# Attention units written out on every engine, and the scores of a quarter ahead of its geometry

### What is the reference?

```python
def _L0_xattn_ref(queries, keys, values, boxes, Wq, bq, Wk, bk, Wv, bv, Wo, bo, Wg, bg):   # H = 16 heads, D_K = 64
    emb = box_relational_embedding(boxes)      # sin and cos of 100 * log(distance or size ratio) * 2 frequencies
    g = jax.nn.relu(jnp.einsum('bnmd,hd->bhnm', emb, Wg) + bg[None, :, None, None])
    q = (queries @ Wq.T + bq).reshape(b, nq, H, D_K).transpose(0, 2, 1, 3)      # k and v alike
    a = jnp.einsum('bhqd,bhkd->bhqk', q, k) / jnp.sqrt(jnp.float32(D_K))
    mn = jax.nn.softmax(jnp.log(jnp.clip(g, 1e-06, None)) + a, axis=-1)
    out = jnp.einsum('bhqk,bhkd->bqhd', mn, v).reshape(b, nq, H * D_V)
    return out @ Wo.T + bo
...
x = x + jnp.tanh(g_xattn[0]) * _L0_xattn_ref(_layernorm(x, axis=-1), ctx_1024, ctx_1024, fside_BxSx4_0, ...)
```

### What was edited?

Every unit of every engine is written out (no hardware loop is left in the attention, and the semaphore increments that accompanied waits on register values are gone), and TensorE issues the scores of a quarter ahead of its geometry and values; the tail's piece stays last.

```diff
-            def exists(self):
-                return not isinstance(self.b, int) or 0 <= self.b < B
+            def exists(self):
+                return 0 <= self.b < B
...
-        def every_unit(eng, step):
-
-            for half in range(2):
-                for w in range(NB):
-                    step(Unit(0, half, w))
-            with eng.Fori(1, B - 1) as b:
-                for half in range(2):
-                    for w in range(NB):
-                        step(Unit(b, half, w))
-            for half in range(2):
-                for w in range(NB):
-                    step(Unit(B - 1, half, w))
+        def every_unit(step):
+
+            for b in range(B):
+                for half in range(2):
+                    for w in range(NB):
+                        step(Unit(b, half, w))
...
                 for c in range(GC):
+
+                    if nxt.exists():
+                        scores(nxt, c)
                     geometry(u, c)
                     if before.exists():
                         values(before, c)
-                    if nxt.exists():
-                        scores(nxt, c)
```

Removed beside each wait on a register value, on SyncE, GpSimd and VectorE (nine places):

```diff
-                pool.sem_inc(relay, 1)
```

More of the change, by code:

```diff
@@ L670, in attend @@
         pro_in, pro_pool, pro_dve, pro_act, pro_pe = (sem(n) for n in ("pro_in", "pro_pool", "pro_dve", "pro_act", "pro_pe"))
-        x_in, raw_in, relay = (sem(n) for n in ("x_in", "raw_in", "relay"))
+        x_in, raw_in = sem("x_in"), sem("raw_in")
         q_in, k_in, v_in, z_in, c_in, y_in = ([sem(f"{n}{i}") for i in range(2)] for n in ("q_in", "k_in", "v_in", "z_in", "c_in", "y_in"))
@@ L725, in after @@
                 wait(sp, s, value)
-                if not isinstance(value, int):
-                    sp.sem_inc(relay, 1)
             sp.dma_start(wo_sb[:], wo.rearrange("(j p) d -> p j d", p=P)).then_inc(pro_in, 16)
@@ L824, in step @@
                     load_rows(u.r - 1)
-            every_unit(sp, step)
+            every_unit(step)
             store_rows(final.r - 1)
@@ L908, in step @@
                     add_bias(u.r - 1)
-            every_unit(pool, step)
+            every_unit(step)
             gather_sums(final.r)
@@ L962, in step @@
                     exponential(nxt, 2)
-            every_unit(act, step)
+            every_unit(step)
         @block.vector
@@ L1042, in tally_up @@
                     dve.wait_ge(tallied, u.r * TALLIED + ((u.w - 2) * QUADS + (q + 1)))
-                dve.sem_inc(relay, 1)
                 at, p = prob[2 * u.half][:, 4 * q:4 * q + 4, :], prob[u.p][:, 4 * q:4 * q + 4, :]
@@ L1099, in step @@
                     clip(third)
-            every_unit(dve, step)
+            every_unit(step)
             for q in range(QUADS):
@@ L1231, in step @@
                         broadcast(r, c)
-            every_unit(pe, step)
+            every_unit(step)
             for q in range(QUADS):
```

### What does the profiler show before the change?

The page is one execution under the profiler, slowest core; times in us unless marked ns, Lnnn a source line. Parts: engine busy times, 40 slices in busy tenths (PEclk is TensorE's granted clock), DMA queues, the critical chain, the costliest instruction groups (busy, mean ns, idle before and its releaser), DMA issues. The chain is left out here.

```text
span 2463.8 us, 49155 instructions
## 1 busy us (share of the span) xinstructions
PE 2168.2 (88%) x16782; PEld 1615.0 (66%) x16782; DVE 1928.1 (78%) x2720; ACT 1306.3 (53%) x1503; POOL 966.2 (39%) x959
## 2 busy tenths in 40 slices
PE   2599999966999999999999999998499299999997
PEld 2356555545666666666666666666277299999997
DVE  6478777755988888788888878898265379999997
ACT  3233333317766666566675656673055266666663
POOL 2122222212333333233333223341136367777777
PEclk8799999988999999999999999999699699999998
DMA  5333333345666666556666656663301577878773
GB/s 147 92 146 129 137 144 138 129 140 143 165 157 163 148 162 158 142 149 153 150 165 156 157 130 156 161 157 86 104 32 69 161 222 219 221 220 221 214 221 94
DMA packets 372102, 373.18 MB, mean 151 GB/s; under 512 B 75771, under 2 KB 335611, under 8 KB 371899
## 3 DMA queue, kind: packets, MB, share of 16 engines
q1 hardware_dynamic: 345080, 350.49, 50.3%
q0 software_dynamic: 22624, 20.26, 4.6%
q10 hardware_dynamic: 4224, 0.07, 0.1%
HBM read 221.23 MB, written 83.40 MB: 124 GB/s over the span
## 5 line engine op out<-in xcount | busy, mean ns | idle before, releaser
L934 ACT ACTIVATE att_prob<-att_ps_s 128x1024 f32<-128x1024 f32 x256 | 256.3, 1024 | 358.4 <-DVE att_prob L1045 283.2
L1023 DVE SCALAR_TENSOR_TENSOR att_prob<-att_ps_g,att_prob 128x512 f32<-128x512 f32 x512 | 328.5, 682 | 99.3 <-PE att_ps_g L1158 96.5
L470 DVE TENSOR_REDUCE prj_top<-prj_ps_s 128x2 f32<-128x1024 f32 x256 | 301.0, 1217 | 96.5 <-PE prj_ps_s L582 96.5
L863 POOL TENSOR_TENSOR att_dist<-att_cm,centre 128x256 f32<-128x256 f32 x128 | 88.7, 713 | 633.2 <-DVE att_turn L1010 395.2
L1172 PE MATMUL att_ps_v<-att_prob,att_v 128*64 128x256 f32 x2048 | 284.5, 400 | 4.1 <-DVE att_acc L1032 4.1
L1158 PEld LDWEIGHTS att_ps_g<-att_wide,att_raw 64*128 64x128 f32 x4096 | 272.4, 190 | 14.3
L1158 PE MATMUL att_ps_g<-att_wide,att_raw 64*128 64x128 f32 x4096 | 273.5, 274 | 0.0
L1138 PE MATMUL att_ps_s<-att_q,att_k 64*128 64x256 f32 x2048 | 266.9, 380 | 0.0
L1045 DVE TENSOR_TENSOR att_prob<-att_prob 128x1024 f32<-128x1024 f32 x192 | 244.3, 1273 | 0.0
L1822 ACT ACTIVATE ex_hid<-ex_ps_h,ex_b 128x256 f32<-128x256 f32 x312 | 148.4, 476 | 170.9 <-PE ex_ps_h L1890 155.0
L1138 PEld LDWEIGHTS att_ps_s<-att_q,att_k 64*128 64x128 f32 x2048 | 197.9, 190 | 25.0
(11 more groups left out here) (270 smaller groups left out, 4948.9 us busy)
## 6 DMA issues: line engine op xcount, KB each, us to landing
ex_w<-in_w SPq DMA_DIRECT2D x78, 1024.0 KB, 5.7
att_raw<-att_feat SPq DMA_DIRECT2D x512, 128.0 KB, 3.3
att_k<-k_rows SPq DMA_DIRECT2D x64, 512.0 KB, 6.5
att_v<-v_rows SPq DMA_DIRECT2D x64, 512.0 KB, 5.4
q_rows<-prj_q_full SPq DMA_DIRECT2D x32, 512.0 KB, 2.7
k_rows<-prj_k_full SPq DMA_DIRECT2D x32, 512.0 KB, 3.5
v_rows<-prj_v_full SPq DMA_DIRECT2D x32, 512.0 KB, 4.4
att_q<-q_rows SPq DMA_DIRECT2D x16, 1024.0 KB
```

The costliest lines, as they stand in the source:

```text
L470: nc.vector.tensor_reduce(top[s.i][:, t, 2 * s.j:2 * s.j + 2], ps_s[t % 2][:], op=ALU.max, axis=AX).then_inc(max_done, 1)
L934: nc.scalar.activation(out, ps_s[q % 2][:].rearrange("p e (a s) -> p e a s", a=2), ACT.Exp).then_inc(exp_done, 1)
L1023: nc.vector.scalar_tensor_tensor(out=p, in0=ps_g[:, e, :].rearrange("p (h n) -> p h n", h=H), scalar=GEO_MIN, in1=p, op0=ALU.max, op1=ALU. ...
```

### How long did it take before?

| what | before |
|---|---|
| time, median of 3 | 2472.3 us |
| the profiled execution, its span | 2465.4 us, 2463.8 us |
| busy in the span: PE, DVE, ACT, POOL | 88%, 78%, 53%, 39% |
| granted TensorE clock, mean | 0.954 |
| 700 to 1740 us (attention): PE, DVE, ACT busy | 986.4, 864.3, 637.8 us of 1040; clock 0.99 |
| instructions | 49155 |
| the attention's first and last geometry matmul start | 572.7 and 1712.2 us |
| ACT idle before the exponential, 650 to 1740 us | on DVE's tally 275.5 us, on PE's scores 62.3 us |

### What did the forecast say?

It took TensorE as 95% busy in the attention, with a nearly as long closed path through all three engines that the new order lengthens. 2472 + 160 - 20 = 2612 us, range 2570 to 2650.

### Faster or slower?

Slower: a run takes 6.3% more time than it did.

The changed kernel takes 2628.1 us (median of 4 runs, 2626.7 to 2632.5) against 2473.0 us before (now of 4 runs): a ratio of 1.063, 95% interval 1.061 to 1.065, slower by 155 us. The profiled execution has a span of 2625.0 us with a mean granted clock of 0.935 (before 2463.8 us and 0.954).

What follows compares the result with a forecast made beforehand.

Steps and rivals of the forecast that it cites:

- The closed path of 14.84 us: Loop through TensorE, VectorE and ScalarE in the attention: a 3.5 us quarter enters behind the wait, 14.8 becomes 18.3 us.
- About as much in w 3, 1 to 2 us in w 0 and w 1: TensorE's stall at scores quarter 2: growth about 3.5 us in w 3, 1 to 2 us each in w 0 and w 1.
- 9 to 11 us for each of 16 halves, 160 us: Stall growth of the four units together in the attention: 9 to 11 us a half, about 160 us for 16 halves.
- Writing out the loop gives back 20 us: Issue gaps at the attention loop's turns vanish: 16.0 us over 5, about 20 us for all.
- The removed increments are worth nothing visible: Semaphore increments dropped with the attention's hardware loop: no visible gain claimed.
- The other side, 2452 us, by earlier fractions: VectorE delivers fractions sooner, ScalarE's block starts earlier, stall stays near 0.8 us, only 20 us gained; chance of faster 0.06.

### Why was the prediction right, and which terms were off?

The main cause of the loss of 155 us is the place of one wait. The scores have two buffers, so the scores of quarter 2 wait for the exponential of quarter 0 of the same unit, and on ScalarE that exponential stands behind 7.7 us of absolute value, sine, cosine, logarithm and three table loads, which start when VectorE finishes its fractions behind geometry quarter 3. The old order had geometry and values of quarter 2 ahead of this wait; the new one has them behind it. TensorE then waits on average 12.0 us in each of the 16 halves of four units (1.69, 4.09, 4.41 and 1.82 us in w 1, 2, 3 and 0 of a half in the middle; the first two halves have more), and its waits for exponentials in the attention rise from 32.7 to 208.0 us. Putting back the scores of quarter 2 alone brought 2628.1 us to 2453.1 us; keeping the new order and making ScalarE's block 3.9 us shorter, by leaving out the sines and the logarithm and with them their table loads, brought 2421.5 us. ScalarE's large idle row, its wait for VectorE's tally of the softmax sums, did not set the time: it is 410 us in the changed kernel and 418 us with the shorter block, which is 207 us faster.

Point by point:

- *The closed path of 14.84 us (geometry quarter 3, VectorE's fractions, ScalarE's block, first exponential, scores quarter 2, next geometry quarter 3) grows by a quarter of TensorE, 3.5 us, to 18.3.* The mechanism was right. It closes in 19.5 us; 1.65 us of that are slower matmuls, so without them it is 17.9. The stall in w 2 grew by 4.09 - 0.83 = 3.3 us.
- *About as much in w 3, 1 to 2 us in w 0 and w 1.* Measured stalls 4.41, 1.82 and 1.69 us, where the half of before had none at this wait. So w 3 was sized 0.9 us too low, and the stalls of a half grew by 11.2 us, just above the 9 to 11.
- *9 to 11 us for each of 16 halves, 160 us.* With the order alone changed and the hardware loop kept, the kernel took 2634.2 us against 2469.5, 165 us more. A half went from 71.1 to 82.0 us, 10.9, but by a sum with three terms that the prediction left out beside the 11.2 us of stall. First, TensorE's clock: behind each of the two long stalls of a half the granted clock was 0.67 for 5.1 us, which costs 2 x 1.65 = 3.3 us a half; with matmuls in the stalls whose result is never read the clock stayed at 1.00 and the kernel took 2578.7 us, 49 us less. Second, the place of the tail's piece: between values and scores instead of between scores and geometry, its quarters are 0.2 us shorter (3.86 for 4.05 in w 3, 5.36 for 5.56 in w 0), 2 us a half by the rows; tried alone, with the scores still behind geometry and values, it gained 13 us. Third, geometry in that half of before waited 1.4 us for the DMA that brings its sines and cosines (the tile att_raw, here raw), and this wait is gone. The first has the opposite sign of the other two and nearly cancels them (3.3 against 3.4 us a half), so it is luck that the total came out this near. The Trainium skill (TensorE: Matmul & The Clock Gate, "HAM oscillation — how this bites in real kernels") describes the first one: waits between blocks of matmuls let the clock fall to half, and each next block starts slow. The trace agrees, with a granted clock of 0.50 from 1034.2 to 1035.7 us and 5.08 for 3.43 us behind stalls of 4.09 us.
- *Writing out the loop gives back 20 us.* Written out in the old order the kernel takes 2440.4 us, so it gives 29 us: the gaps of 16.0 us, and 7 us of geometry's waits for raw, whose transfers start up to 0.9 us sooner after the sine. The rest lies within the 8.3 us by which TensorE's busy time fell: behind four of the five turns the granted clock was 0.50 to 0.66 for 5 us. (All five gaps lie in the 16.0 us, so there was nothing to add for a whole of 20.) But in the new order writing out gives only about 6 us (2634.2 us with the loop, 2628.1 without; the two intervals overlap, and from end to end they allow up to 17). With the loop and the new order the gaps are still 11.6 us, but behind each of the five the stall of 1.82 us in w 0 is missing, and the clock behind them is 1.00: most of a gap takes the place of a wait that comes anyway. So the term was too small in one setting and too large in the one that counted. This is the step that failed in the sum: it added a gain read from a kernel bound by TensorE to one bound by the path.
- *The removed increments are worth nothing visible.* Not tried apart from the loop, so this stays open; their effect is inside the 29 us. The diff removes eight of them, not nine.
- *The other side, 2452 us, by earlier fractions.* This would have needed ScalarE's block to start some 3 us earlier against geometry. The last step of the fractions starts 3.34 us after geometry quarter 3 (1022.60 - 1019.26), and 3.33 us after it before the change; VectorE cannot run ahead, since the fractions stand behind its multiplication of that geometry.

Of the 188 us between the written-out kernel in the old order and the changed one (11.8 us a half on average; 82.0 for 70.1 in one in the middle), the rows give: more stall at the one wait about 11 us a half (12.0 for 1.05), slower matmuls 3.3, the tail's place -2.0; what is left over, some -0.5, fits the waits for raw (7.0 us in all) that are gone. This split is read from two traces; what the experiments show is 49 us for the clock, 175 us for the quarter-2 scores with all that hangs on them (the clock too), and 13 us for the tail's place.

A remark on the table loads: in the shortened block three loads of 1.28 us and their small gaps are gone, 3.91 us in all. The Trainium skill (ScalarE: Activation LUTs, "What ACT_TABLE_LOAD costs") gives about 1283 ns for the load, which agrees, and a further drain of about 1380 ns for every switch. That drain does not show here: the sine's load starts at 1024.98, 0.01 us after the activation ahead of it ends, and the sine starts at 1026.28, 0.02 us after the load ends.

### What carries over to other kernels?

An order that is cyclically the same is not the same once a wait of the cycle has little slack: note which job sits directly behind the late wait, and what is ahead of it that could have filled the time. Find the closed path through all engines, measure its length beside the bound engine's period, and count how much the new order puts into it; a large idle row on an engine off that path (ScalarE's 410 us for the tally) says nothing. A gain measured while one engine is the bound must not be added to a change that makes another path the bound. And a stall of about 4 us on TensorE should be priced with the slower matmuls behind it.

### What did the runs show of the hardware?

- A stall of 4.1 to 4.4 us on TensorE was followed by a stretch at a granted clock of 0.67 over 5.1 us, with matmuls of one quarter at 5.08 instead of 3.43 us; after stalls of 1.7 to 1.8 us the clock stayed at 1.00. In the kernel before, gaps at the loop's turns of 3.64, 3.75, 2.88 and 2.97 us were followed by 0.66, 0.66, 0.66 and 0.50 over 5 us, and one of 2.72 us by 1.00. So a gap's length does not tell it alone: a wait of 2.31 us for raw was followed by 0.66, one of 2.41 us by 1.00.
- Matmuls without use of 2.81 us inside a stall, with 0.98 and 0.30 us of idle time on either side, kept the clock at 1.00 and made the kernel 49 us faster.
- A turn of the hardware loop made a gap of 3.2 us on average on TensorE (16.0 us for 5, the longest 3.8). Where TensorE waited for another engine anyway, the gaps were 11.6 us and writing out the loop gained only about 6 us.
- The same tail matmuls cost 0.2 us less a quarter between values and scores than between scores and geometry. The trace shows where: directly behind the scores geometry starts 0.67 us after the last group of score matmuls has started, the tail's piece only 0.96 us after it, while behind the values either starts after 1.01 us; 0.08 us come back, as geometry's own first group is that much shorter behind the tail. Why this is so is not shown.
